# Graph layer and routed feed-forward: where the biases' halves, the routing tables and W2's halves are made, and how the choice of experts is divided

**Profile.** How to read it: one execution, slowest core, us unless ns; L and a number is a source line. 1 busy time by engine, 2 the same in 40 slices (tenths; PEclk the granted TensorE clock), 3 DMA queues, 4 the chain that set the end, 5 groups by cost and what they waited for, 6 DMA issues and landing times.

```text
span 676.7 us, 23731 instructions
## 1 busy us (share of the span) xinstructions
PE 596.0 (88%) x8461; PEld 558.1 (82%) x8461; DVE 569.5 (84%) x1938; ACT 505.3 (75%) x952; POOL 509.4 (75%) x538
## 2 busy tenths in 40 slices
PE   3788788787775659999999999999999999999994
PEld 2678777787313549999999999999999999999994
DVE  6699998887999959888888888888888888888874
ACT  3888888888856837877777777777777877777772
POOL 8999999898859646577777777777777777776773
PEclk9889999999855569999999999999999999999999
DMA  6255655579009911111111211212112111111110
GB/s 194 63 158 157 186 185 160 167 212 255 17 6 13 11 25 44 31 48 49 51 46 47 51 47 46 51 47 51 46 47 51 50 47 47 51 46 48 51 54 28
DMA packets 54427, 50.47 MB, mean 75 GB/s; under 512 B 23010, under 2 KB 39538, under 8 KB 54324
## 3 DMA queue, kind: packets, MB, share of 16 engines
q1 hardware_dynamic: 44624, 29.83, 23.0%
q0 software_dynamic: 9056, 19.12, 11.1%
q10 hardware_dynamic: 644, 0.12, 0.1%
HBM read 31.81 MB, written 17.24 MB: 72 GB/s over the span
## 4 chain that ended last, share of the span: by engine, by line
PE 70%; DVE 7%; DMA 6%; ACT 5%; issue 5%; POOL 5%; ACTq 0%; POOLq 0%; DVEq 0%; SPq 0%
PE banks L1075 59%; DMA token_rows<-scales 5%; ACT xd L821 5%; PE banks L960 4%; PE banks L968 3%; PE banks L1082 3%; PE banks L976 2%; POOL y L596 2%; DMA gnn_b_col<-in_gnn_b 1%; DVE stats L1161 1%; DVE wts L1207 1%; DVE stats L1143 1%; POOL wts L586 0%; POOL b_h L584 0%; DMA tile_row<-token_rows,list_i 0%
## 5 line engine op out<-in xcount | busy, mean ns | idle before, releaser
L1498 DVE TENSOR_TENSOR hid_l<-banks,hid_h 128x1024 f16<-128x1024 f32 (+1 forms) x155 | 175.1, 1130 | 56.3 <-ACT banks L918 52.2
L916 ACT ACTIVATE hid_h<-banks 128x1024 f16<-128x1024 f32 (+1 forms) x155 | 147.2, 950 | 97.1 <-PE banks L1075 97.1
L1075 PE MATMUL banks<-xh,wts 128*128 128x128 f16 x2264 | 217.4, 220 | 2.0 <-DVE xl L1396 1.8
L1075 PE MATMUL banks<-wts,hid_h 128*128 x2264 | 217.0, 219 | 0.0
L1075 PE MATMUL banks<-wts,hid_l 128*128 x1132 | 205.2, 219 | 0.2
L1075 PE MATMUL banks<-xl,wts 128*128 128x128 f16 x1132 | 199.5, 220 | 0.0
L747 POOL DMA_INDIRECT tile_row<-token_rows,rest_i x149 | 154.1, 1034 | 50.1 <-issue 40.3
L1075 PEld LDWEIGHTS banks<-xh,wts 128*128 x2264 | 180.6, 98 | 3.9 <-DVE xl L1396 2.9
L1075 PEld LDWEIGHTS banks<-wts,hid_h 128*128 128x128 f16 x2264 | 174.2, 98 | 3.0 <-issue 0.2
L753 POOL DMA_INDIRECT out<-result,rest_i x122 | 123.4, 1012 | 65.0 <-DVE result L1460 43.1
L918 ACT ACTIVATE banks<-banks 128x1024 f32<-128x1024 f32 (+1 forms) x155 | 144.7, 934 | 4.9
(11 more groups left out here) (272 smaller groups left out, 1002.9 us busy)
## 6 DMA issues: line engine op xcount, KB each, us to landing
x_in<-in_x SPq DMA_DIRECT2D x32, 256.0 KB, 2.7
adj_in<-in_adj SPq DMA_DIRECT2D x32, 256.0 KB, 3.1
token_rows<-x SPq DMA_DIRECT2D x32, 256.0 KB, 4.2
tile_row<-token_rows,rest_i POOLq DMA_INDIRECT x149, 2.7
w_f<-in_w SPq DMA_DIRECT2D x2, 1024.0 KB, 8.5
out<-result,rest_i POOLq DMA_INDIRECT x122, 2.3
token_rows<-scales SPq DMA_DIRECT2D x1, 448.0 KB, 36.5
tile_row<-token_rows,list_i POOLq DMA_INDIRECT x6, 2.7
```

Source lines behind the costliest of these rows:

```text
L916: act.activation(hid_h[:, u % 3, 0:k], z, ACT.Gelu, scale=1.0 / WSCALE).then_inc(hh_ok, 1)
L1075: last = pe.matmul(out, stationary, moving, start=start, stop=stop)
L1498: dve.tensor_tensor(hid_l[:, u % 3, 0:k], z_u, hid_h[:, u % 3, 0:k], ALU.subtract).then_inc(hl_ok, 1)
```

**Timings so far.**

| what | time |
|---|---|
| the profiled execution | 678.47 us, its span 676.7 us |
| busy in the span: PE, DVE, ACT, POOL | 596.0, 569.5, 505.3, 509.4 us |
| a unit in the middle of the graph stage, from one `aggT` product to the next in the chain | 4.69 us (139.78, 144.46, 149.15) |
| last unit's logits scaled (DVE L1150) | 176.99 us |
| number of the chosen pair ready (DVE L1279) | 192.14 us |
| routing columns written (DMA token_rows<-scales) | 200.25 us, for 36.53 us |
| lists of the first six tiles ready (DVE L1388) | 236.42 us |
| first gather (POOL L747) | 237.82 us |
| first product of the experts (PE L1075) | 245.36 us |
| ACT goes on with the rounds of the lists (L890), idle before it | 208.13 us, 9.77 us |

**Computes.**

```python
# graph layer: x, adj are (128, 128, 128)
degree = adj.sum(-1)
norm_adj = adj * degree[:, :, None]**-0.5 * degree[:, None, :]**-0.5
x = x + relu(norm_adj @ (layernorm(x) @ W.T + b))
# experts: E = 8, H = 512
xt = layernorm(x).reshape(16384, 128)
probs = softmax(xt @ Wr + br)
top_p, top_idx = top_k(probs, 2)
weights = top_p / top_p.sum(-1, keepdims=True)
xn = (xt - mean(xt)) * rsqrt(var(xt) + 1e-5)
h = gelu((xn * ln_g[e] + ln_b[e]) @ W1[e] + b1[e])      # erf gelu, per expert e
y = h @ W2[e] + b2[e]
out = x + sum over the two chosen experts of weight * y
```

**Modification.** Several things move. POOL's `high_biases` goes to ACT: b1's halves in step 32 of its loop (b1's low half by DVE in step 33), b2's while the lists are made. `small_weights` goes from step 2 to step 33 of ACT. The tables go from steps 3 to 6 of POOL to behind its loop; only `pair_no` stays, in step 3, with a semaphore of its own. ACT's high halves of W2 go from the tail of the graph stage to the gap ahead of the rounds of the lists, and its scaled copy of W2 is dropped. W2's low halves go from POOL to DVE (`low_of_w2`), which makes them from the unscaled W2 in one instruction each, spread over the head of the experts' tiles; PE waits for them only ahead of the first second-layer product. The first part of the choice of experts covers 96 graphs, and the second 32.

```diff
+            def pair_numbers():
...
+                last.then_inc(numbers_ok, 1)
-            def high_biases():
-                pool.wait_ge(small_ld, 16 * SMALL)
-                pool.wait_ge(lean_ok, LEAN)
-                pool.wait_ge(y_ok, 3)
-                pool.tensor_scalar(b1_hl[0:E, :], b1_in[0:E, :], WSCALE, None, ALU.mult).then_inc(b1_ok, 1)
...
-                pool.tensor_scalar(b1_hl[32:32 + E, :], b1_in[32:32 + E, :], WSCALE, None, ALU.mult).then_inc(b1_ok, 1)
...
-                pool.tensor_scalar(b2_h[32:33], b2_in[32:33], WSCALE, None, ALU.mult).then_inc(b2_ok, 1)
...
-                pool.tensor_scalar(wts[0:1, :, B2:WPE], b2_in[0:1], WSCALE, None, ALU.mult).then_inc(b2_ok, 1)
...
-                if isinstance(t.i, int) and t.unit(0)[0] == 2:
-                    high_biases()
-                if isinstance(t.i, int) and SEEDS <= t.unit(0)[0] < SEEDS + 4:
-                    tables(t.unit(0)[0])
+                if isinstance(t.i, int) and t.unit(0)[0] == SEEDS:
+                    pair_numbers()
 
             steps(pool, RING_A, UNITS, STAT2, step)
-
-            for e in range(E):
-                pool.wait_ge(w2s_ok, e + 1)
-                pool.tensor_tensor(wts[:, e, W2L:W2L + H], w2_f[:, e, :], wts[:, e, W2H:W2H + H],
-                                   ALU.subtract).then_inc(w2l_ok, 1)
-
 
             made = [0]
 
@@ -650,6 +628,8 @@
                 last.then_inc(path_ok, 1)
 
             s = {n: t[:, :] for n, t in sm.items()}
+            tables()
+            pool.wait_ge(numbers_ok, 1)
             along_the_path()
             pool.wait_ge(share_ok, 1)
             then(pool.tensor_tensor(s["w2"], s["e"], s["w1"], ALU.mult))
@@ -802,6 +782,11 @@
             act.wait_ge(prep_ps, 2)
             act.activation(lnT[:, :], bank[4][:, 0:2 * E], ACT.Copy, scale=WSCALE).then_inc(mix_ok, 1)
             act.activation(wr_sb[:, 0:E], bank[4][:, 2 * E:3 * E], ACT.Copy).then_inc(prep_ok, 1)
+
+            def high_biases(high, given, made):
+                act.wait_ge(small_ld, 16 * SMALL)
+                act.wait_ge(lean_ok, LEAN)
+                act.activation(high, given, ACT.Copy, scale=WSCALE).then_inc(made, 1)
 
             def small_weights():
                 act.wait_ge(lean_ok, LEAN)
@@ -844,18 +829,15 @@
                     ge(act, x1T_ps, u + 1)
                     ge(act, lg_ps, u - 1)
                     act.activation(x1T[:, r % 2], bank[3][:, :], ACT.Copy).then_inc(x1T_ok, 1)
-                if isinstance(t.i, int) and t.unit(0)[0] == 2:
+                if isinstance(t.i, int) and t.unit(0)[0] == UNITS:
+                    high_biases(b1_hl[0:E, :], b1_in[0:E, :], b1_ok)
+                    high_biases(b1_hl[32:32 + E, :], b1_in[32:32 + E, :], b1_ok)
+                if isinstance(t.i, int) and t.unit(0)[0] == UNITS + 1:
                     small_weights()
-                if isinstance(t.i, int) and t.unit(0)[0] >= W_STEP - 1:
+                if isinstance(t.i, int) and t.unit(0)[0] >= W_STEP:
                     halves(t.unit(0)[0] - W_STEP)
 
             def halves(k):
-                if 0 <= k + 1 < E:
-                    if (k + 1) % (E // 2) == 0:
-                        act.wait_ge(w2_ld[(k + 1) // (E // 2)], 16)
-                    act.activation(wts[:, k + 1, W2H:W2H + H], w2_f[:, k + 1, :], ACT.Copy,
-                                   scale=WSCALE).then_inc(w2h_ok, 1)
-                    act.activation(w2_f[:, k + 1, :], w2_f[:, k + 1, :], ACT.Copy, scale=WSCALE).then_inc(w2s_ok, 1)
                 if 0 <= k - 1 < E:
                     act.wait_ge(mix_ps, k)
                     act.activation(wts[:, k - 1, W1H:W1H + H], bank[W1_BANK[k - 1]], ACT.Copy).then_inc(w1h_ok, 1)
@@ -863,7 +845,7 @@
             steps(act, RING_A, UNITS, TURN, step)
 
 
-            act.wait_ge(consts, CONSTS)
+            act.wait_ge(numbers_ok, 1)
             first = UNITS + TURN - W_STEP
             for k in range(first, E):
                 halves(k)
@@ -874,6 +856,7 @@
             halves(E)
             act.wait_ge(gap_ok, 1)
             act.activation(sm["e"][:, :], sm["t1"][:, :], ACT.Exp).then_inc(exp_ok, 1)
+            act.wait_ge(consts, CONSTS)
             act.activation(graph_before[:, :, :], later[:, :].unsqueeze(2).to_broadcast([P, B, PAIRS]),
                            ACT.Copy).then_inc(wide_ok, 1)
             act.wait_ge(count_ps, 1)
@@ -882,6 +865,12 @@
             act.activation(iota_lo[:, :, :], low_no[:, :].unsqueeze(2).to_broadcast([P, P, WB]), ACT.Copy).then_inc(wide_ok, 1)
             act.activation(iota_ge[:, :, :], iota_hi[:, :].unsqueeze(2).to_broadcast([P, LISTS + 1, DVE_HI]),
                            ACT.Copy).then_inc(wide_ok, 1)
+            high_biases(b2_h[32:33], b2_in[32:33], b2_ok)
+            high_biases(wts[0:1, :, B2:WPE], b2_in[0:1], b2_ok)
+            for k in range(E):
+                if k % (E // 2) == 0:
+                    act.wait_ge(w2_ld[k // (E // 2)], 16)
+                act.activation(wts[:, k, W2H:W2H + H], w2_f[:, k, :], ACT.Copy, scale=WSCALE).then_inc(w2h_ok, 1)
             act.wait_ge(slot_ok, 1)
 
             for n in range(ROUNDS):
@@ -1046,8 +1035,6 @@
                       stop=True).then_inc(tiles_ps, 1)
 
             pe.wait_ge(w1l_ok, E)
-            pe.wait_ge(w2l_ok, E)
-            pe.wait_ge(b2_ok, 3)
             pe.wait_ge(table_ok, 1)
 
             def places():
@@ -1112,6 +1099,9 @@
                     v = u - 2
                     pe.wait_ge(hl_ok, v + 1)
                     ge(pe, res_ok, v - 1)
+                    if v == 0:
+                        pe.wait_ge(w2l_ok, E)
+                        pe.wait_ge(b2_ok, 3)
                     for n in range(places_of(v)):
                         o = bank[6 + v % 2][:, n * D:(n + 1) * D]
                         mm(o, ones_2[:, :], weight(v, n, B2), True, False)
@@ -1199,19 +1189,26 @@
                     dve.tensor_tensor(xs[:, r % 2], y[:, r % 2, 0:GPU], dinv[:, r], ALU.mult)
                     dve.scalar_tensor_tensor(nms[:, r % 2], mr[:, r % 2], 1.0, dinv[:, r], ALU.add,
                                              ALU.mult).then_inc(xs_ok, 1)
-                if isinstance(t.i, int) and t.unit(0)[0] == 4:
-                    low_biases()
+                if isinstance(t.i, int) and t.unit(0)[0] == UNITS + 1:
+                    low_b1()
+
+            def low_of_w2(e):
+                dve.wait_ge(w2h_ok, e + 1)
+                dve.scalar_tensor_tensor(wts[:, e, W2L:W2L + H], w2_f[:, e, :], WSCALE, wts[:, e, W2H:W2H + H], ALU.mult,
+                                         ALU.subtract).then_inc(w2l_ok, 1)
 
             def low_of_w1(e):
                 dve.wait_ge(w1h_ok, e + 1)
                 dve.tensor_tensor(wts[:, e, W1L:W1L + H], bank[W1_BANK[e]], wts[:, e, W1H:W1H + H],
                                   ALU.subtract).then_inc(w1l_ok, 1)
 
-            def low_biases():
-                dve.wait_ge(b2_ok, 2)
+            def low_b1():
                 dve.wait_ge(b1_ok, 2)
                 dve.scalar_tensor_tensor(b1_hl[32:32 + E, :], b1_in[32:32 + E, :], WSCALE, b1_hl[32:32 + E, :], ALU.mult,
                                          ALU.subtract).then_inc(b1_ok, 1)
+
+            def low_b2():
+                dve.wait_ge(b2_ok, 2)
                 dve.scalar_tensor_tensor(wts[32:33, :, B2:WPE], b2_in[32:33], WSCALE, b2_h[32:33], ALU.mult,
                                          ALU.subtract).then_inc(b2_ok, 1)
 
@@ -1226,12 +1223,13 @@
             s = {n: t[:, :] for n, t in sm.items()}
 
             def top_two(half, part):
-                gs = slice(half * B // 2, (half + 1) * B // 2)
+                gs = slice(half * B * 3 // 4, B * 3 // 4 + half * B // 4)
+                graphs = gs.stop - gs.start
                 lg, big, is_it, iota = logits[:, gs, :], wide[:, gs, :], mask[:, gs, :], iota_e[:, gs, :]
-                per_e = lambda ap: ap[:, gs].unsqueeze(2).to_broadcast([P, B // 2, E])
+                per_e = lambda ap: ap[:, gs].unsqueeze(2).to_broadcast([P, graphs, E])
                 h = {n: t[:, gs] for n, t in sm.items()}
                 if part == 0:
-                    then(dve.tensor_tensor(lg, lg, br_all[:, :].unsqueeze(1).to_broadcast([P, B // 2, E]), ALU.add))
+                    then(dve.tensor_tensor(lg, lg, br_all[:, :].unsqueeze(1).to_broadcast([P, graphs, E]), ALU.add))
                 if part == 1:
                     then(dve.tensor_reduce(h["m1"], lg, AX.X, ALU.max))
                     then(dve.tensor_tensor(is_it, lg, per_e(sm["m1"]), ALU.is_equal))
@@ -1250,7 +1248,7 @@
             def first_half(k):
                 if k == 0:
                     dve.wait_ge(pool_ok, 2)
-                    dve.wait_ge(lg_ok, UNITS // 2)
+                    dve.wait_ge(lg_ok, UNITS * 3 // 4)
                 top_two(0, k)
 
             steps(dve, RING_A, UNITS, SCALED, step)
@@ -1479,13 +1477,20 @@
```

(65 more changed lines are left out.)

**Forecast.** Where the change acts, chains across engines were taken to bound the kernel. Head -4.4, tail +2.5, choice behind the stage -4.5 and experts' head +1.2 sum to -5.2 us, so 673.4 us, range 671.0 to 676.0.

**After the run.** Run time stayed within half a per cent, down by 0.43%.

| | median | runs |
|---|---|---|
| before | 678.56 us | 678.33 to 679.76 (7) |
| after | 675.88 us | 675.14 to 676.95 (7) |

The ratio is 0.9957, with a 95% interval of 0.9947 to 0.9967: the kernel is faster by 2.7 us, about half of the forecast 5.2.

A forecast was written before the change was run, and what follows sets the result against it.

The forecast's parts named there:

- The tail: Tail of the graph stage: wider choice operations on nearly full DVE, mixing weights and b1 halves on ACT; loss about 2.5 us.
- The head: Head of the graph stage: without POOL's bias operations and ACT's mixing weights, units 2 to 7 start earlier; gain 4.4 us.
- The choice behind the stage: Behind the graph stage: remaining choice covers half as many graphs, without POOL's subtractions beside it; gain 4.5 us.
- The experts' head: Head of the experts: DVE gets 6.5 us of low halves, partly filling waits, the rest delaying first tiles; loss 1.2 us.
- The way to slower: Added DVE and ACT work in tail and experts' head delays PE fully, head gains little: about 680.5 us; slower 0.04.

**Why the prediction was right in direction and range, and half wrong in size.**

The forecast was 673.4 us (671.0 to 676.0), a gain of 5.2 us; the kernel went from 678.56 to 675.88. The sum had four terms, for four stretches of the span: the head of the graph stage (start to the `aggT` product of the last unit), its tail (to that unit's scaled logits), the choice of experts behind it (to the number of the chosen pair), and the experts' head (from the lists of the first six tiles on). They missed in different ways. That the time fell inside the range, 0.12 us from its edge, was in part luck: the tail cost 4.1 us more than forecast and the choice gave 1.3 less, but the head gave 1.9 us more and the experts' head cost 0.8 less.

- **The main cause of the outcome: a new wait ate the gain.** The head became 6.32 us shorter and the tail 6.55 us longer. In the tail VectorE stood 5.88 us, because its low half of the bias b1 was put at the end of its step 33 and needs the high half that ScalarE makes at the end of its step 32, while VectorE's steps run ahead of ScalarE's. With that one instruction put two steps later, and all else as changed, the kernel took 671.07 us, 4.8 less than the change (4.4 by the distance of each from the kernel before beside it).
- **The tail, forecast +2.5 us, was +6.55.** This is the step that failed. The forecast added up the work put on each engine (wider choice operations, 2.45 us of mixing weights, two bias halves) and did not ask at what time the engine that needs a result comes to it. The timelines of before had both times: VectorE had ended its step 33 at 161.53 us, ScalarE its step 32 at 166.32, and ScalarE's two halves (1.26 us after the change) come on top of that, so a wait of about 6 us could be read ahead. With the wait taken out, the stretch was 17.01 us against 13.78. These 3.2 us are near the forecast in size, but not for its reason: with the biases' halves made where they were before the change, and the wider choice and the mixing weights in the tail, the stretch took 14.22 us, so those two cost 0.4. The other 2.8 came only with b1's halves in the tail: VectorE's 0.68 us for the low one, and TensorE at a granted clock of 0.52 for some 7 us (1.00 in that stretch before, and with the biases back), with last logits that waited 1.22 us for it. Why the clock fell there stays open.
- **The head, forecast -4.4 us, was -6.32.** The start of unit 2, forecast at 20.6 us, came at 20.57. Units 2 to 7 were forecast at the steady 4.69 us each, 23.5 in all, and took 21.6 against 25.4 before: units 2 to 4 follow each other at 3.49 and 3.96 us, while the pipeline fills. Three things had held the head, and the forecast named two, ScalarE's mixing weights and POOL's biases. The third is POOL's tables: with them unit 5 came 6.20 us behind unit 4, and 4.7 to 4.8 in the kernels without them, so that they held about 1.5 us; this is read from the traces, and no run put them back alone. With the biases put back on POOL the head lost 4.58 us (0.36 of it a later first unit), and with the mixing weights put back on ScalarE 3.3 us and the whole kernel took 678.67 us, no faster than before.
- **The choice behind the stage, forecast -4.5 us, was -3.23.** Two effects were right: half as many graphs (0.42 us an operation in place of 0.69), and an end of the slow-down beside POOL's subtractions (1.32 us beside them; 0.69 with the same shape when only POOL's tables ran). The eleven operations went from 9.1 to 4.3 us, where the forecast had 8.9 and 3.9. The waits for W1's halves were put at 0.5 us and were 1.51, since W1's fifth product took 2.05 us at a granted clock near 1.2 GHz. Without the wait for b1 that product took 1.10 us, and the stretch 10.62 us against 15.15, the forecast 4.5.
- **But the new division of the choice was not itself what gained.** With 64 graphs inside the graph stage and 64 behind it in place of 96 and 32, and the rest of the change, the kernel took 675.23 us, not to be told from 675.88: while VectorE limits the tail, each operation costs there what it saves behind. With the wait for b1 out of the way, the traces give 96 and 32 a gain of about 2 us; by the times it is less sure.
- **The experts' head, forecast +1.2 us, was +0.38.** The low halves of W2 and b2 on VectorE filled its waits at the first rows, and the first product came 7.60 us behind the lists in place of 8.94; more than that win, by 0.4 us, was lost behind it. A difference of that size can't be put down to the change: in four other kernels with the same instructions in this stretch it took 439.8 to 440.1 us, against 440.66 in the kernel after and 440.28 before. In them the store of the routing columns took 31.1 to 35.2 us and landed a microsecond or more ahead of the lists, where in the other two it took 36.5 and landed 0.2 us behind them. ScalarE's gap ahead of the rounds of the lists held its 6.4 us of halves, 2.59 of 9.77 us were left.
- **The way to slower, put at about 680.5 us, was added up wrong.** It was said to have a head that gains little, but 678.56 + 5 + 6 - 4.5 gives 685.1, and 680.7 only with the head's whole 4.4 us. The forecast did not use it.

The terms as measured are -6.32 + 6.55 - 3.23 + 0.02 + 0.38 = -2.60 us (0.02 is the making of the lists), the difference of the two spans (676.7 and 674.1).

**What to carry to other kernels.**

In a software-pipelined loop, step n of one engine is not at the time of step n of another. Before an operation that needs another engine's result is hung onto a step, read from the trace when each engine comes to its place, and put the consumer where the producer has long passed; one 0.68 us instruction in the wrong step cost this kernel 4.4 to 4.8 us. And when several engines' work holds the same stretch, take all of it off or expect little. Work moved between two stretches is only a gain where the receiving stretch has another limit: even with the wait gone, the biases' move made the kernel no faster (671.07 us with it, 671.51 with the biases where they had been).

**What the runs showed of the hardware.**

TensorE's clock, once TensorE had stood, made the products behind it dearer. Windows of the kernel after (columns: stretch, us, busy time of each engine with instructions, granted clock, DMA share, GB/s):

```profile
161.00:177.00 16.00, 11.37 (x50) 6.71 (x49) 14.66 (x53) 8.32 (x22) 8.40 (x6) 0.89 0.08 21
177.00:189.00 12.00, 9.20 (x11) 2.30 (x11) 9.94 (x28) 4.77 (x8) 5.65 (x61) 0.58 0.00 1
179.80:189.30 9.50, 9.49 (x11) 2.27 (x11) 7.54 (x22) 3.55 (x6) 3.30 (x49) 0.51 0.00 1
```

Timeline of PE, the kernel after:

```profile
175.55 1.12 PE L983 MATMUL banks<-w_f,mix 128*128 128x512 f32 x2
...
179.81 2.05 PE L983 MATMUL banks<-w_f,mix 128*128 128x512 f32 x2 [2.81 <-DVE wts L1202]
...
187.40 2.00 PE L983 MATMUL banks<-w_f,mix 128*128 128x512 f32 x2
```

The same pair of products took 1.12 us before TensorE stood for 2.81 us and 2.05 after, the lower of its two levels (1.2 GHz). They went on without a gap, and the one at 187.40 still took 2.00; from 179.80 to 189.30 the granted clock was 0.51. With b1's low half two steps later it was 0.52 from 165.90 to 173.00, after TensorE had stood 1.24 and 0.98 us.

POOL's gathers were slower beside low halves on VectorE. The first gathers of the kernel after, timeline of POOL:

```profile
237.38 1.33 POOL L727 DMA_INDIRECT tile_row<-token_rows,list_i  x1 [0.30 <-issue]
239.01 1.51 POOL L727 DMA_INDIRECT tile_row<-token_rows,list_i  x1 [0.30 <-issue]
240.83 1.36 POOL L727 DMA_INDIRECT tile_row<-token_rows,list_i  x1 [0.30 <-issue]
242.50 0.99 POOL L727 DMA_INDIRECT tile_row<-token_rows,list_i  x1 [0.30 <-issue]
```

Before, the same gathers took 1.00, 0.99 and 1.00 us. The slow ones stand beside VectorE's 0.69 us subtractions with two inputs in SBUF, as its choice operations had been slow beside POOL's. Not every gather beside them is slow: the next one (243.79) took 0.99 us, though a pair of subtractions ran from 244.07. That it is these instructions and not the others of that stretch was argued from the times, and no run took them away alone. The Trainium skill, "SBUF — State Buffer", section "SBUF: two separate sides", describes one pair of ports that VectorE and GpSimd take by an exclusive lock for a whole instruction, a VectorE instruction with two SBUF inputs among those that take it, against a GpSimd operation that reads SBUF; with the 1.32 against 0.69 us of one choice operation, with and without POOL's subtractions beside it, the traces agree.
